# Histogram rows and destination one-hots taken as bits out of words, in a graph-convolution kernel with an on-chip sort

## What was changed

- Histogram rows: before, the 7 low bits of a destination and the 6 of a source's block are each written as one-hot bytes, four to a 32-bit word, one unit per word value (29 units of 142 columns in 11 batches, equality and product of two tensors). Now four words per edge are made ahead (`bit4`, one for each side and half), whose single set bit stands for the place; a unit shifts all four and masks them with `TWOS` (8 units of 4 x 130 words in 12 batches). A one-hot byte is then 2 in place of its value before, and the constants 0.5 that undo it become 0.25.
- Destination one-hots of the groups: before, the same product of two tensors as for the sources. Now `bit32` holds a word with one set bit, and eight shift-and-mask operations write the matrix, in another order of bytes, so TensorE reads it with a stride. The evictions scale by 0.5.
- Start: the key is put together with fewer operations, most constants are made at a late turn (`late_constants`), the index clamp and the glue matrices at the turn after, and GpSimd's fills of pads and of `octal` (now half as long) wait for the first stage of the sort.

```diff
-LOW, HIGH, HW, LW = 64, 100, 25, 16
-BCOL = 142
+LOW, HIGH, HW = 64, 100, 25
+ROWS = 128
+BCOL = 130
...
-UNITS = LW + 13
-ROWS = 4 * UNITS
+UNITS = 8
...
+ONE_BITS = 0x3F800000
+TWOS = 0x40404040
...
+        dst32 = [at(h * OH_HALF + OH_SIDE, OH_SIDE, I32).rearrange("p (k i n) -> p i k n", k=4, i=8) for h in range(2)]
+        dst8 = [at(h * OH_HALF + OH_SIDE, OH_SIDE, FP8).rearrange("p (w n j) -> p w n j", w=32, j=4) for h in range(2)]
...
-        rows32 = [at(k, ROWS_B, I32).rearrange("p (w n) -> p w n", n=BMAX) for k in rows_at]
+        rows32 = [at(k, ROWS_B, I32).rearrange("p (k i n) -> p i k n", k=4, n=BMAX) for k in rows_at]
...
+            pool.wait_ge(sorted_to, 2)
             for pad in cols_pad:
                 ins = nc.gpsimd.memset(pad, 0)
             ins.then_inc(pads_zero, 1)
-            iota(octal[:], [[0, 2 * NH * GC], [1, 8]], 0, 0).then_inc(octal_set, 1)
+            iota(octal[:], [[0, NH * GC], [1, 8]], 0, 0).then_inc(octal_set, 1)
...
-                                         ACT.Copy, saturate=False).then_inc(evicted, 1)
+                                         ACT.Copy, scale=0.5, saturate=False).then_inc(evicted, 1)
...
-            V.tensor_scalar(k0, dst_i, K_DCH - 7, 63 << K_DCH, ALU.logical_shift_left, ALU.bitwise_and)
-            V.tensor_scalar(k1, dst_i, P - 1, K_DST, ALU.bitwise_and, ALU.logical_shift_left)
-            V.tensor_scalar(a16, src_i, K_BLK - 7, 63 << K_BLK, ALU.logical_shift_left, ALU.bitwise_and)
-            link(V.tensor_scalar(b16, src_i, P - 1, GUARD, ALU.bitwise_and, ALU.bitwise_or))
-            V.tensor_tensor(k0, k0, k1, ALU.bitwise_or)
-            link(V.tensor_tensor(a16, a16, b16, ALU.bitwise_or))
-            link(V.tensor_tensor(key_i, k0, a16, ALU.bitwise_or))
...
-            V.tensor_scalar(keys[0], key_i.bitcast(F32), sign[:, 0:1], None, ALU.mult).then_inc(sorted_to, 1)
+            V.tensor_scalar(k1, dst_i, P - 1, K_DST, ALU.bitwise_and, ALU.logical_shift_left)
+            V.tensor_scalar(k0, dst_i, K_DCH - 7, 63 << K_DCH, ALU.logical_shift_left, ALU.bitwise_and)
+            link(V.tensor_scalar(one_s, src_i, K_BLK - 7, 63 << K_BLK, ALU.logical_shift_left, ALU.bitwise_and))
+            V.scalar_tensor_tensor(out=k1, in0=src_i, scalar=P - 1, in1=k1, op0=ALU.bitwise_and, op1=ALU.bitwise_or)
+            link(V.tensor_tensor(k0, k0, one_s, ALU.bitwise_or))
...
+            V.scalar_tensor_tensor(out=k0, in0=k1, scalar=guard_i[:, 0:1], in1=k0, op0=ALU.bitwise_xor, op1=ALU.bitwise_or).then_inc(sorted_to, 1)
...
-            V.tensor_scalar(one_s, src_i, 26 - 7, 3 << 26, ALU.logical_shift_left, ALU.bitwise_and)
-            link(V.tensor_scalar(lo_q, dst_i, 2, LW - 1, ALU.arith_shift_right, ALU.bitwise_and))
-            V.tensor_scalar(src_i, src_i, 9, None, ALU.arith_shift_right)
-            link(V.tensor_scalar(one_l, dst_i, 26, 3 << 26, ALU.logical_shift_left, ALU.bitwise_and))
-            for tile in (one_s, one_l):
-                ins = V.tensor_scalar(tile, tile, ONE8, None, ALU.bitwise_or)
-            link(ins)
+            for side, (node, at_bit) in enumerate(((dst_i, 0), (src_i, PLO))):
+                V.tensor_scalar(place_c, node, 26 - at_bit, 3 << 26, ALU.logical_shift_left, ALU.bitwise_and)
+                V.tensor_scalar(mid_c, node, 21 - at_bit, 7 << 23, ALU.logical_shift_left, ALU.bitwise_and)
+                link(V.tensor_scalar(half_c, node, 5 + at_bit, 1, ALU.arith_shift_right, ALU.bitwise_and))
+                link(V.scalar_tensor_tensor(out=place_c, in0=place_c, scalar=float(ONE_BITS), in1=mid_c, op0=ALU.add, op1=ALU.add))
+                for half in range(2):
+                    ins = V.scalar_tensor_tensor(out=bit4[:, 2 * side + half, :], in0=half_c, scalar=float(half), in1=place_c.bitcast(F32),
+                                                 op0=ALU.is_equal, op1=ALU.mult)
+                link(ins)
...
-                    code, one, value = (lo_q, one_l, u) if u < LW else (src_i, one_s, u - LW)
-                    ins = V.scalar_tensor_tensor(out=rows32[n % BUFS][:, u, 0:c1 - c0], in0=code[:, c0:c1], scalar=float(value),
-                                                 in1=one.bitcast(F32)[:, c0:c1], op0=ALU.is_equal, op1=ALU.mult)
+                    ins = V.tensor_scalar(rows32[n % BUFS][:, u, :, 0:c1 - c0], bit4[:, :, c0:c1].bitcast(I32), abs(6 - u), TWOS,
+                                          ALU.logical_shift_left if u <= 6 else ALU.arith_shift_right, ALU.bitwise_and)
...
             def on_turn(step, cur, stages, turns):
                 histogram(units_by(stages, turns + 1))
+                if turns == HIST_END:
+                    late_constants()
+                if turns == HIST_END + 1:
+                    glue_matrices()
+                    clamp_indices()
...
+                V.tensor_tensor(octets[:, 0:nt, :].rearrange("p n (w k) -> p n w k", k=2), octal[:, 0:nt, :].rearrange("p n (w k) -> p n w k", k=2),
+                                mid_16[:, 0:nt, :].rearrange("p n (o k) -> p n o k", o=1).to_broadcast((P, nt, 4, 2)), ALU.is_equal)
+                for v in range(4):
+                    V.scalar_tensor_tensor(out=quads[:, v, 0:nt], in0=top, scalar=float(v), in1=one.bitcast(F32), op0=ALU.is_equal, op1=ALU.mult)
+                for v in range(4):
+                    ins = V.scalar_tensor_tensor(out=bit32[:, v, 0:nt], in0=top2, scalar=float(v + 2), in1=place.bitcast(F32), op0=ALU.is_equal, op1=ALU.mult)
...
-                for s in range(2):
-                    ins = V.tensor_tensor(oh32[h][s][:, 0:(b - a) * 32].rearrange("p (n v w) -> p n v w", w=8, v=4),
-                                          thirds[:, s * NT + a:s * NT + b, :].rearrange("p n (o w) -> p n o w", o=1).to_broadcast((P, b - a, 4, 8)),
-                                          quads[:, :, s * NT + a:s * NT + b].rearrange("p v (n o) -> p n v o", o=1).to_broadcast((P, b - a, 4, 8)), ALU.mult)
+                n = b - a
+                V.tensor_tensor(src32[h][:, 0:n * 32].rearrange("p (n v w) -> p n v w", w=8, v=4),
+                                octets[:, a:b, :].rearrange("p n (o w) -> p n o w", o=1).to_broadcast((P, n, 4, 8)),
+                                quads[:, :, a:b].rearrange("p v (n o) -> p n v o", o=1).to_broadcast((P, n, 4, 8)), ALU.mult)
+                for i in range(8):
+                    ins = V.tensor_scalar(dst32[h][:, i, :, 0:n], bit32[:, :, a:b].bitcast(I32), abs(6 - i), TWOS,
+                                          ALU.logical_shift_left if i <= 6 else ALU.arith_shift_right, ALU.bitwise_and)
...
-                    ins = MM(pp[gp % 3][:, (n - n0) * P:(n - n0 + 1) * P], oh8[h][0][:, n - a, :], oh8[h][1][:, n - a, :], start=True, stop=True)
+                    ins = MM(pp[gp % 3][:, (n - n0) * P:(n - n0 + 1) * P], src8[h][:, n - a, :], dst8[h][:, :, n - a, :], start=True, stop=True)
```

## What the kernel has to compute

```python
def gcn_conv(x, W, b, src, dst, n):
    h = x @ W
    s = jnp.concatenate([src, jnp.arange(n)])
    d = jnp.concatenate([dst, jnp.arange(n)])
    deg = jax.ops.segment_sum(jnp.ones(s.shape[0]), d, num_segments=n)
    dis = jnp.where(deg > 0, jax.lax.rsqrt(jnp.maximum(deg, 1e-12)), 0.0)
    msgs = h[s] * (dis[s] * dis[d])[:, None]
    return jax.ops.segment_sum(msgs, d, num_segments=n) + b

user_vec = user_emb[user_idx]                                  # 512 x 32
g = relu(gcn_conv(service_emb, W1, b1, src, dst, 6250))        # 6250 x 32
g = gcn_conv(g, W2, b2, src, dst, 6250)
ctx = g[context_idx].reshape(512, 96)
out = concatenate([user_vec, ctx], axis=1) @ fc_W + fc_b       # 512 x 6250
```

## The kernel as it stood

| what | value |
|---|---|
| time, median of 3 runs | 904.52 us (903.64 to 904.8) |
| profiled execution: time / span | 905.85 us / 904.0 us |
| VectorE (DVE) busy | 724.2 us, 80% of the span |
| TensorE (PE) busy | 609.4 us, 67% |
| ScalarE (ACT) busy | 523.5 us, 58% |
| GpSimd (POOL) busy | 187.4 us, 21% |
| L719, histogram rows, VectorE | 77.5 us, 319 instructions |
| L917, one-hots, VectorE | 165.7 us, 52 instructions |
| L549, step columns, ScalarE | 183.7 us, 275 instructions |
| L606, evictions, ScalarE | 282.4 us, 307 instructions |

### Its profile

The page is one execution under the profiler, slowest core; times in us unless marked ns, Lnnn a source line. Parts: engine busy times, 40 slices in busy tenths (PEclk is TensorE's granted clock), DMA queues, the critical chain, the costliest instruction groups (busy, mean ns, idle before and its releaser), DMA issues.

```text
span 904.0 us, 21426 instructions
## 1 busy us (share of the span) xinstructions
PE 609.4 (67%) x9442; PEld 556.7 (62%) x9442; DVE 724.2 (80%) x1287; ACT 523.5 (58%) x717; POOL 187.4 (21%) x128
## 2 busy tenths in 40 slices
PE   0430664647357645212699888899898898999698
PEld 0330664647357645212688788888888888999443
DVE  9999899999999987972999999999999721111176
ACT  0595778878878511121599999999999930000000
POOL 3000000020000000054266555665540000000310
PEclk9995875788677865555799999999999999999899
DMA  5000000000000000021054433334430069987177
GB/s 110 0 1 0 1 1 0 2 4 1 0 1 2 1 1 1 0 72 37 12 202 167 163 145 129 132 132 150 167 156 3 2 283 397 350 318 295 13 280 291
DMA packets 28223, 90.88 MB, mean 101 GB/s; under 512 B 18493, under 2 KB 20414, under 8 KB 25566
## 3 DMA queue, kind: packets, MB, share of 16 engines
q1 hardware_dynamic: 16126, 74.66, 21.3%
q0 software_dynamic: 3648, 6.69, 3.3%
q10 hardware_dynamic: 8352, 8.11, 2.6%
HBM read 45.29 MB, written 44.16 MB: 99 GB/s over the span
## 4 chain that ended last, share of the span: by engine, by line
DVE 60%; PE 22%; issue 7%; ACT 6%; another core or an unknown queue 2%; POOL 1%; DMA 1%; DVEq 0%; SPq 0%; POOLq 0%; ACTq 0%
DVE arena L917 13%; DVE arena L729 13%; DVE arena L730 12%; PE pp L1206 11%; DVE arena L719 5%; PE pp L1320 5%; PE pp L1133 3%; ACT arena L606 2%; DVE arena L906 2%; DVE arena L903 2%; ACT arena L549 2%; DVE arena L872 1%; POOL arena L503 1%; PE pp L1190 1%
## 5 line engine op out<-in xcount | busy, mean ns | idle before, releaser
L606 ACT ACTIVATE arena<-pp 128x1024 fp8e4<-128x1024 f32 x307 | 282.4, 1063 | 52.2 <-PE pp L1190 35.8
L503 POOL DMA_INDIRECT arena<-ordered_keys,window x98 | 163.1, 1665 | 309.5 <-DMA ordered_keys<-arena 193.1
L1190 PE MATMUL pp<-arena 128*128 128x128 fp8e4 x2401 | 189.1, 222 | 41.7 <-DVE arena L917 35.1
L549 ACT ACTIVATE arena<-arena,neg_word 128x568 fp8e4<-128x568 bf16 (+1 forms) x275 | 183.7, 768 | 0.0
L1190 PEld LDWEIGHTS pp<-arena 128*128 128x128 fp8e4 x2401 | 142.8, 99 | 55.7 <-issue 24.6
L917 DVE TENSOR_TENSOR arena<-arena 128x3072 int32<-128x3072 bf16 (+3 forms) x52 | 165.7, 3229 | 0.1
L1206 PE MATMUL psY<-arena 128*128 128x96 bf16 x2401 | 152.8, 207 | 9.5 <-issue 7.3
L1133 PE MATMUL pp<-ident,arena 128*128 128x128 f32 x234 | 50.3, 399 | 132.2 <-DVE arena L730 132.2
L729 DVE TENSOR_TENSOR arena<-arena 128x832 f32<-128x832 f32 (+2 forms) x153 | 133.0, 869 | 7.7 <-ACT arena L565 3.9
L730 DVE TENSOR_TENSOR arena<-arena 128x832 f32<-128x832 f32 (+2 forms) x153 | 132.8, 868 | 0.0
L1206 PEld LDWEIGHTS psY<-arena 128*128 128x128 fp8e4 x2401 | 123.7, 99 | 10.8 <-issue 7.6
(11 more groups left out here) (176 smaller groups left out, 405.2 us busy)
## 6 DMA issues: line engine op xcount, KB each, us to landing
adjacency_spill<-arena SPq DMA_DIRECT2D x9, 3136.0 KB, 11.3
arena<-adjacency_spill SPq DMA_DIRECT2D x9, 3136.0 KB, 12.4
out_dram<-arena SPq DMA_DIRECT2D x12, 512.0 KB, 2.8
out_dram<-arena ACTq DMA_DIRECT2D x8, 512.0 KB, 2.8
arena<-in_L_rec_fc_W_dram SPq DMA_DIRECT2D x1, 3125.0 KB, 11.1
arena<-in_L_rec_fc_b_dram SPq DMA_DIRECT2D x1, 3125.0 KB, 12.7
out_dram<-arena ACTq DMA_DIRECT2D x4, 565.0 KB, 3.0
arena<-ordered_keys,window POOLq DMA_INDIRECT x98
```

What stands on the lines that cost most here:

```text
L503: nc.gpsimd.indirect_dma_start(gath[:, k, q, :], None, ordered, bass.IndirectOffsetOnAxis(ap=window[:, q, d:d + 1], axis=0)).then_inc(gat[ ...
L549: ins = nc.scalar.activation(cols8[n % BUFS][:, 4 * u:4 * u + 4, 0:c1 - c0], high4[:, :, c0:c1], ACT.Sign, bias=neg_word[:, u:u + 1], satu ...
L606: nc.scalar.activation(adj8[g % SLOTS][:, n0 * P:n1 * P], pp[gp % 3][:, 0:(n1 - n0) * P], ACT.Copy, saturate=False).then_inc(evicted, 1)
L1190: ins = MM(pp[gp % 3][:, (n - n0) * P:(n - n0 + 1) * P], oh8[h][0][:, n - a, :], oh8[h][1][:, n - a, :], start=True, stop=True)
```

## On the chip

Change in run time: -2.9%.

The changed kernel took 878.67 us (median of 8 runs, 877.29 to 880.13), the kernel before 904.62 us beside it (903.64 to 908.48): a ratio of 0.9709, 95% interval 0.9694 to 0.9724. The profiled execution took 881.3 us, its span is 879.5 us (before: 904.0). It lies 2.6 us above its median, the profiled one of before 1.2 us above its own, so the 24.5 us between the spans stand beside 25.9 us between the medians.

A forecast was written before the change was run, and what follows sets the result against it. The prediction took VectorE to bound both the sort and the adjacency groups. The sort's 12 us, 11 us over eleven groups and 3 us while the first ones fill made 26 us off: 878 us, range 862 to 893.

The forecast's parts named there:

- the two causes: VectorE bounds both stages that change: the sort, to gain 12 us, and the adjacency groups, to gain 11 and 3 us.
- The main cause: In sort and groups: VectorE bounds both, its work filling a group's period of 24.8 us, so less work there saves time.
- The start's cost: Before the sort: fewer scalar but more two-tensor operations for keys and codes, nine instead of three, cost about 9 us.
- keys that begin earlier: At the start: constants that held the keys back until 11.48 us move later, giving about 4 us back.
- The 3 us set aside: In the sort: constants paid again late, with GpSimd's delayed fills beside the sort, cost about 3 us.
- The histogram's units: In the sort: units fall from 72 to about 33 us; after waiting at turns and ScalarE's extra work, 20 us remain.
- The groups' period: In the adjacency groups: ScalarE's evictions and copies make a floor of 23.4 us, so the period ends near 23.8 us.
- VectorE's work in a group: In the groups: eight scalar operations of about 0.27 us replace one of 3.35; VectorE falls to about 21.4 us.
- How many groups gain: In the groups: 11 us saved over eleven groups, and 3 us while the first ones fill.
- The way to slower: Strided-output scalar operations run one word a cycle and strided destination reads make TensorE the groups' limit: 910 us; slower 0.06.

## Looking back

### Why the prediction was right, and where its terms were not

The time was forecast at 878 us and came out at 878.67, because the two causes were right and the errors of their sizes cancelled: by the traces the sort gave 13.5 us where 12 were forecast, the groups 9.9 where 14 were, and behind them the spans differed by 1.1 us. That the median came within 1 us is luck.

**The main cause.** VectorE bounded both the sort and the groups (in a group of 24.78 us it idled for 0.1), and the change takes work from it in both: a shift-and-mask operation with one tensor operand takes 0.36 us for 520 words, one with two tensors 0.60 for 512. With the groups' one-hots put back alone, the groups' period returned from 23.3 to 24.78 us and their end moved by 10.3 us. With the histogram put back alone, the sort ended 8.0 us later. With the start changed alone, the sort of the kernel before ended 5.7 us earlier. Added up, the three are 24.0 us beside the 24.5 between the spans.

**The start's cost.** Keys and codes (the words from which the histogram's units are cut) were forecast to cost 9 us more on VectorE; they cost 9.2 (keys 2.0 less, codes 11.2 more). The forecast of 4 us for keys that begin earlier was 1 too high, since the edges are not there before 8.5 us. The 3 us set aside for constants made late and for GpSimd's delayed fills were the wrong step here: with the start changed alone the sort gained 5.7 us, more than the 5.0 us of earlier and shorter keys, so the late work cost nothing. It stands at the last turns, where VectorE waited 1.5 and 2.1 us for the copies back in any case.

**The histogram's units.** 39 us of saving were forecast, of which 20 would remain; the units saved 36, and 19 remained. What ate it was forecast as waiting at the turns and ScalarE's own histogram work, 19 us. Measured against the kernel with the old units and everything else new, it is 13.5 us of waits at the turns and 3.4 us between stages that now follow one another without a unit in between. ScalarE's own histogram work grew from 183.7 to 187.9 us; what part of the waits comes from it is not shown. That the waits are VectorE's saved work and not a new bound was shown by putting more units at the turns: the waits fell from 20.6 to 13.5 us and the sort ended 4.0 us earlier.

**The groups' period.** Forecast near 23.8 us, by ScalarE's 23.4 and some loss at hand-overs; measured 23.3, with hardly a loss: ScalarE idles for 0.15 us of 23.33. That it now sets the period was shown from both sides. With 1.1 us more of VectorE's work a group, the period stayed at 23.1 to 23.3 us. With the evictions cut from eight tiles to seven (the eighth tile's counts are left out), a late group fell from 22.85 to 21.0 us; the middle ones fell by 0.1 to 1.2 us only, leaving aside one with a longer standstill of TensorE, which is told of below. What holds them then is TensorE's stream, with 21.2 to 21.6 us busy and 0.7 to 2.2 us idle, most of it in standstills whose cause stays open; VectorE still waited 0.3 to 1.0 us a group, so it comes close behind.

**VectorE's work in a group** was forecast at 21.4 us and is 22.2. The term that was mis-sized is the price of the eight shift-and-mask operations: 0.27 us each by the rate of long contiguous operations, 0.34 us measured over 400 words that are read and written in four runs. Had ScalarE not been the bound, the forecast would have been off by this.

**How many groups gain.** The forecast took 1 us from eleven groups and 3 us from the filling ones. The first groups were not bound by VectorE alone before, since ScalarE idled in them for 0.0 and 0.2 us: from the first copy of the sums (ScalarE's copy that ends a group) to the third they took 46.07 us before and 46.74 after. The 8 groups behind them gave 8.3 us, the rest 1.1, and the stretch from the sort's end to the first copy 1.1. In one of the 8 TensorE stood still for 2.5 us behind nothing that the profile shows, and ran at a granted clock of 0.53 for the 3.6 us behind it. In the kernel before it stood still for 1.6 us at the same place, and VectorE's pace hid that (24.81 us, against 24.78 for its neighbours); in the changed kernel no slack is left, and the period of that group was 26.14 us. The forecast had no such term.

**The way to slower** that was named had two parts, and neither came. It was that scalar operations with strided output run no faster than two-tensor ones, and that the strided read of the destinations makes TensorE the groups' limit. But 520 words took 0.36 us from start to start, where a two-tensor operation over 512 needs about 0.60. And the strided read costs TensorE next to nothing: eight tiles take 0.46 us where they took 0.45. The 64 ns a tile of the counting, from which this was argued, does not grow with the columns that are read either: with 128 in place of 116 it is 63 ns.

The Trainium skill, "VectorE: DVE Perf Modes", section "Mode 2×_2P — use both read ports for one tensor", says that an operation with a single tensor source in SBUF can use both read ports and give two results a cycle even for fp32, while one with two tensor sources can't. The trace agrees, with 32-bit integers: 1,664 words take 0.94 us from start to start with one tensor and about 1.9 with two.

### What to carry to other kernels

Price a cheaper instruction by what the engine does with the time: in a stage where it waits for others at fixed points, work placed there was free, and shortening it only lengthens the wait. When one engine's work is cut, add up the next engine's work over the same period first: here VectorE went from 24.8 to 22.2 us while ScalarE stood at 23.3, so a cut of 2.6 us was worth 1.45. Count the slack that goes with it too: a standstill of TensorE that the old pace had hidden came out at 2.8 us. Take the rate of an instruction from rows of the same shape, runs and strides, not from the longest one.

### What the runs showed of the hardware that was not expected

- A VectorE operation that waits for the one just before it starts 1.05 us after it in place of 0.94 us for the same sort stage: 0.11 us for the dependence, which an independent operation in between hides. The Trainium skill, "VectorE: DVE Perf Modes", section "The DRAIN you can't avoid", says of a chain of eight copies that a semaphore after each costs nothing extra; here, where the next operation waits on it, the trace shows 0.11 us, so that figure does not carry over to this case.
- GpSimd's gather issues (the indirect DMAs) took 1.24 us on average where they took 1.67 before, and 1.67 again with the old one-hots put back. Of the 17 that take over 1.5 us in the changed kernel, 16 overlap VectorE's two-tensor one-hot operation (29 of 30 before); the others take about 0.95 us. It moved nothing here, since GpSimd waits for TensorE's pace.
- TensorE stands still inside its stream of matmuls with no wait named, and not in the changed kernel alone: in all eight profiled kernels it does so in the same group, 6.6 to 6.8 us after the same copy of the sums, behind the third of eight matmuls, for 1.5 to 2.6 us. In the changed kernel, where it idled for 2.54 us, eight tiles then take 0.85 us in place of 0.46, at a granted clock of 0.53 (near the lower of its two levels, 1.2 GHz) for 3.6 us. The cause of the standstill stays open.

```profile
624.07 0.61 PE L1203 MATMUL pp<-arena 128*128 128x128 fp8e4 x5 [2.54 <-issue]
```
